# The sparse experts of the first layer: two fp32 products, each written as three passes in a rounded format

## What was changed

The weights, the tokens and the gated hidden values are each split into a high part, rounded to the F32R format by a ScalarE copy, and a low part, the rest, made by a VectorE subtraction and also stored as F32R. Each product becomes three matmuls on these parts (high by high, high by low, low by high). The weights are split once, ahead of the first unit; the tokens once per block, the gated values once per unit. The split gated values have three buffers, and the output product now runs two units behind the hidden product instead of one. Two steps of the norm on VectorE move to later units.

```diff
-                    pe.matmul(h_ps[:, i % 2, :], w1[:, e, :], src[:, cols], start=True, stop=True).then_inc(s_h, 1)
+                if e == 0:
+                    pe.wait_ge(s_shigh, b + 1)
+                    pe.wait_ge(s_slow, b + 1)
+                if i == 0: pe.wait_ge(s_wlow, 1)
+                pe.matmul(h_ps[:, i % 2, :], w1_high[:, e, :], src_high[:, cols], start=True, stop=False)
+                pe.matmul(h_ps[:, i % 2, :], w1_high[:, e, :], src_low[:, cols], start=False, stop=False)
+                pe.matmul(h_ps[:, i % 2, :], w1_low[:, e, :], src_high[:, cols], start=False, stop=True).then_inc(s_h, 1)
...
-                    pe.wait_ge(s_gated, i)
-                    pe.matmul(o_ps[:, b % 2, :], w2[:, e, :], gated[:, (i - 1) % 2, :], start=False, stop=(e == PAIRS - 1)).then_inc(s_used, 1)
+                if i == 0: pe.wait_ge(s_wlow, 2)
+                pe.wait_ge(s_glow, i + 1)
+                pe.matmul(o_ps[:, b % 2, :], w2_high[:, e, :], gated_high[:, i % 3, :], start=False, stop=False)
+                pe.matmul(o_ps[:, b % 2, :], w2_high[:, e, :], gated_low[:, i % 3, :], start=False, stop=False)
+                pe.matmul(o_ps[:, b % 2, :], w2_low[:, e, :], gated_high[:, i % 3, :], start=False, stop=(e == PAIRS - 1)).then_inc(s_used, 1)
...
+            for i in range(len(units) + 2):
+                if i < len(units): hidden_product(i)
+                if i >= 2: out_product(i - 2)
...
         @block.scalar
+            def high_tokens(b):
+                act.activation(src_high[:, b * QB:(b + 1) * QB], src[:, b * QB:(b + 1) * QB], ACT.Copy).then_inc(s_shigh, 1)
+            def high_gated(i):
+                act.wait_ge(s_gated, i + 1)
+                if i >= 3: act.wait_ge(s_used, i - 2)
+                act.activation(gated_high[:, i % 3, :], gated[:, i % 2, :], ACT.Copy).then_inc(s_ghigh, 1)
+            high_tokens(0)
+            act.activation(w1_high[:, :, :], w1[:, :, :], ACT.Copy).then_inc(s_whigh, 1)
+            act.activation(w2_high[:, :, :], w2[:, :, :], ACT.Copy).then_inc(s_whigh, 1)
             for i, (b, e) in enumerate(units):
                 act.wait_ge(s_h, i + 1)
                 if i >= 2: act.wait_ge(s_gated, i - 1)
                 act.activation(hidden[:, i % 2, :], h_ps[:, i % 2, :], ACT.Relu, bias=b1(e)).then_inc(s_relu, 1)
+                if i: high_gated(i - 1)
+                if e == 1 and b + 1 < NB: high_tokens(b + 1)
                 if b and e == 5: ln.normalise(act, b - 1)
                 if b and e == 7: ln.finish(act, b - 1)
+            high_gated(len(units) - 1)
...
         @block.vector
+            def low_gated(i):
+                dve.wait_ge(s_ghigh, i + 1)
+                if i >= 3: dve.wait_ge(s_used, i - 2)
+                dve.tensor_tensor(gated_low[:, i % 3, :], gated[:, i % 2, :], gated_high[:, i % 3, :].bitcast(F32), ALU.subtract).then_inc(s_glow, 1)
+            low_tokens(0)
+            dve.wait_ge(s_whigh, 1)
+            dve.tensor_tensor(w1_low[:, :, :], w1[:, :, :], w1_high[:, :, :].bitcast(F32), ALU.subtract).then_inc(s_wlow, 1)
+            dve.wait_ge(s_whigh, 2)
+            dve.tensor_tensor(w2_low[:, :, :], w2[:, :, :], w2_high[:, :, :].bitcast(F32), ALU.subtract).then_inc(s_wlow, 1)
             for i, (b, e) in enumerate(units):
                 dve.wait_ge(s_relu, i + 1)
                 dve.wait_ge(s_g, i + 1)
-                if i >= 2: dve.wait_ge(s_used, i - 1)
+                if i >= 2: dve.wait_ge(s_ghigh, i - 1)
+                if i >= 2: dve.wait_ge(s_glow, i - 1)
                 dve.tensor_tensor(gated[:, i % 2, :], hidden[:, i % 2, :], g_ps[:, i % 2, :], ALU.mult).then_inc(s_gated, 1)
-                if e == 1 and b: finish(dve, b - 1)
-                if e == 4 and b: ln.statistics(dve, b - 1)
+                if i: low_gated(i - 1)
+                if e == 2 and b + 1 < NB: low_tokens(b + 1)
+                if e == 3 and b: finish(dve, b - 1)
+                if e == 5 and b: ln.statistics(dve, b - 1)
+            low_gated(len(units) - 1)
```

More of the change, by code:

```diff
@@ L1329, in moe_ffn @@
         sem = c.semaphores.of(tag)
-        hidden = sb("hidden", [P, 2, QB]); gated = sb("gated", [P, 2, QB]); total = sb("total", [P, 2, QB])
+        hidden = sb("hidden", [P, 2, QB]); gated = sb("gated", [P, 2, QB]); short = lambda n, s: ctx.enter_context(nc.sbuf_tensor(tag + n, s, F32R))
+        w1_high = short("w1_high", [P, PAIRS, P]); w1_low = short("w1_low", [P, PAIRS, P]); w2_high = short("w2_high", [P, PAIRS, D]); w2_low = short("w2_low", [P, PAIRS, D])
+        src_high = short("src_high", [P, S]); src_low = short("src_low", [P, S]); gated_high = short("gated_high", [P, 3, QB]); gated_low = short("gated_low", [P, 3, QB])
+        total = sb("total", [P, 2, QB])
         h_ps = ctx.enter_context(nc.psum_tensor(tag + "h_ps", [P, 2, QB], F32))
@@ L1335, in moe_ffn @@
         s_total = sem("total_ready"); s_x = sem("x_ready")
+        s_whigh = sem("high_weights_ready"); s_wlow = sem("low_weights_ready"); s_shigh = sem("high_tokens_ready"); s_slow = sem("low_tokens_ready")
+        s_ghigh = sem("high_gated_ready"); s_glow = sem("low_gated_ready")
         units = [(b, e) for b in range(NB) for e in range(PAIRS)]
@@ L1341, in _, with hidden_product @@
         def _(pe):
[L1342 to L1346, removed]
-                    pe.matmul(h_ps[:, i % 2, :], w1[:, e, :], src[:, cols], start=True, stop=True).then_inc(s_h, 1)
[L1348 to L1355, removed]
-                    pe.wait_ge(s_gated, i)
-                    pe.matmul(o_ps[:, b % 2, :], w2[:, e, :], gated[:, (i - 1) % 2, :], start=False, stop=(e == PAIRS - 1)).then_inc(s_used, 1)
-                    if b and e == 3: ln.turn(pe, b - 1)
-                    if b and e == 6: ln.turn_back(pe, b - 1)
+            def hidden_product(i):
+                b, e = units[i]
+                cols = slice(b * QB, (b + 1) * QB)
+                if i >= 2: pe.wait_ge(s_relu, i - 1)
+                if e == 0:
[5 more added lines that the diff above has]
+                pe.matmul(h_ps[:, i % 2, :], w1_low[:, e, :], src_high[:, cols], start=False, stop=True).then_inc(s_h, 1)
+                if i >= 2: pe.wait_ge(s_gated, i - 1)
+                pe.matmul(g_ps[:, i % 2, :], c.pick_pair[0:48, e, :], rows_bf[:, cols], start=True, stop=True).then_inc(s_g, 1)
@@ new lines, in out_product @@
+            def out_product(i):
+                b, e = units[i]
+                if e == 0:
+                    if b >= 2: pe.wait_ge(s_total, b - 1)
+                    pe.matmul(o_ps[:, b % 2, :], b2_rows[:, :], rows[:, b * QB:(b + 1) * QB], start=True, stop=False)
+                if i == 0: pe.wait_ge(s_wlow, 2)
[3 more added lines that the diff above has]
+                pe.matmul(o_ps[:, b % 2, :], w2_low[:, e, :], gated_high[:, i % 3, :], start=False, stop=(e == PAIRS - 1)).then_inc(s_used, 1)
+                if b and e == 3: ln.turn(pe, b - 1)
+                if b and e == 6: ln.turn_back(pe, b - 1)
@@ L1383, in _, with low_tokens @@
         def _(dve):
+            def low_tokens(b):
+                cols = slice(b * QB, (b + 1) * QB)
+                dve.wait_ge(s_shigh, b + 1)
+                dve.tensor_tensor(src_low[:, cols], src[:, cols], src_high[:, cols].bitcast(F32), ALU.subtract).then_inc(s_slow, 1)
+            def low_gated(i):
[7 more added lines that the diff above has]
+            dve.tensor_tensor(w2_low[:, :, :], w2[:, :, :], w2_high[:, :, :].bitcast(F32), ALU.subtract).then_inc(s_wlow, 1)
             for i, (b, e) in enumerate(units):
```

## The computation

```python
def _moe_ffn(x, gate_w, w1, b1, w2, b2):      # EF = 16 experts, KF = 2, FH = 64, D = 128
    gates = _topk_gates(x @ gate_w, KF)       # zero for all but the two best experts
    h = jax.nn.relu(jnp.einsum('bsd,edh->bseh', x, w1) + b1)
    out = jnp.einsum('bseh,ehd,bse->bsd', h, w2, gates)
    return out + jnp.einsum('bse,ed->bsd', gates, b2)
```

## The kernel as it stood

| | |
|---|---|
| median of three runs | 1952.86 us (1948.09 to 1957.55) |
| the profiled execution: its own time, its span | 1959.53 us, 1957.7 us |
| mean granted TensorE clock, of full speed | 0.906 |
| first hidden product, end of the last output product of `moe_ffn` | 1188.88 us, 1270.89 us |
| TensorE busy from 1230 to 1250 us, granted clock | 20.00 of 20 us, 1.00 |
| VectorE, ScalarE busy in the same 20 us | 8.79 us, 7.85 us |
| granted clock from 1190 to 1210 us | 0.83 |
| Relu of a unit (ScalarE, 128x512 f32) | 0.69 us |
| copy of 128x512 f32 from SBUF on ScalarE (line 631, to bf16) | 0.63 us |

### One profiled run, no edit

How to read it: one execution, slowest core, us unless ns; L and a number is a source line. 1 busy time by engine, 2 the same in 40 slices (tenths; PEclk the granted TensorE clock), 3 DMA queues, 4 the chain that set the end, 5 groups by cost and what they waited for, 6 DMA issues and landing times. The chain is left out here.

```text
span 1957.7 us, 30764 instructions
## 1 busy us (share of the span) xinstructions
PE 1705.1 (87%) x10564; PEld 792.0 (40%) x10564; DVE 1263.8 (65%) x3381; ACT 1040.0 (53%) x1734; POOL 183.4 (9%) x282
## 2 busy tenths in 40 slices
PE   5489999999897779799999989947898989985997
PEld 3222322222433342588888543322232323233664
DVE  2478989898378328655555444446898989836233
ACT  4246767677354644355555442433576767743442
POOL 0200000000100010000000340020000000010563
PEclk9678999999898869999999988966898989996998
DMA  3311111100200030500000000032111110025112
GB/s 121 91 50 37 42 42 42 42 23 24 65 1 0 1 97 1 151 1 1 1 1 1 1 0 1 1 80 60 34 45 45 44 45 23 23 71 172 39 43 91
DMA packets 60768, 80.77 MB, mean 41 GB/s; under 512 B 13472, under 2 KB 41688, under 8 KB 60312
## 3 DMA queue, kind: packets, MB, share of 16 engines
q1 hardware_dynamic: 57256, 72.12, 12.1%
q0 software_dynamic: 2496, 5.14, 1.0%
q10 hardware_dynamic: 864, 1.57, 0.3%
HBM read 45.56 MB, written 35.56 MB: 41 GB/s over the span
## 5 line engine op out<-in xcount | busy, mean ns | idle before, releaser
L375 ACT ACTIVATE att_probs<-att_s 128x1024 f32<-128x1024 f32 (+3 forms) x640 | 538.6, 900 | 314.7 <-PE att_s L413 198.5
L335 DVE TENSOR_REDUCE att_pmax<-att_p 128x1 f32<-128x512 f32 x768 | 484.5, 683 | 69.3 <-PE att_p L400 64.8
L400 PE MATMUL att_p<-kb,qb 64*128 64x512 bf16 (+3 forms) x1280 | 360.0, 382 | 47.1 <-DVE att_pmax L335 25.5
L432 PE MATMUL att_acc<-att_probs,vb 128*9 128x512 f32 (+3 forms) x2560 | 324.1, 561 | 0.0
L413 PE MATMUL att_s<-qb,kb 64*128 64x512 bf16 (+3 forms) x1280 | 277.5, 376 | 36.7 <-DMA qb<-att_turned 31.6
L400 PEld LDWEIGHTS att_p<-kb,qb 64*128 64x128 bf16 x1280 | 97.2, 95 | 411.9 <-DVE att_pmax L335 229.8
L334 DVE CUSTOM_DVE_ANT_0 att_masked<-att_p,consts 128x128 bf16<-128x128 f32 (+3 forms) x512 | 232.2, 484 | 39.7 <-PE att_p L400 38.5
L1097 PE MATMUL moa_s_ps<-keys,queries 128*128 128x512 f32 (+3 forms) x352 | 133.4, 485 | 8.0 <-ACT moa_probs L1221 6.2
L1114 PEld LDWEIGHTS moa_acc<-values,moa_turned 128*128 128x128 f32 x1024 | 121.5, 192 | 11.6 <-issue 11.0
L1114 PE MATMUL moa_acc<-values,moa_turned 128*128 128x128 f32 x1024 | 124.8, 275 | 0.0
L1221 ACT ACTIVATE moa_probs<-moa_s_ps,moa_negmax 128x512 f32<-128x512 f32 x128 | 86.2, 685 | 49.1 <-DVE moa_negmax L1187 42.7
(11 more groups left out here) (313 smaller groups left out, 2230.7 us busy)
## 6 DMA issues: line engine op xcount, KB each, us to landing
o_parts<-att_o_sb SPq DMA_DIRECT2D x62, 256.0 KB, 2.4
band<-moa_turned SPq DMA_DIRECT2D x8, 512.0 KB, 4.2
exp_w_sb<-in_L_ffn_w SPq DMA_DIRECT2D x4, 1024.0 KB, 10.2
att_strips<-o_parts SPq DMA_DIRECT2D x12, 256.0 KB, 3.5
near<-band SPq DMA_DIRECT2D x16, 192.0 KB, 3.8
kb<-k_rows SPq DMA_DIRECT2D x28, 96.0 KB
qb<-q_rows SPq DMA_DIRECT2D x28, 96.0 KB
choice_rows<-in_empty_rows SPq DMA_DIRECT2D x1, 2515.5 KB, 10.6
```

The lines of the kernel that those rows point to most:

```text
L335: else: dve.tensor_reduce(place, p1[:, bank, 0:w], AX.X, ALU.max).then_inc(s_free, 1)
L375: act.activation(probs[:, x%N_PROBS, :, 0:w], s2[:, x%2, :, 0:w], ACT.Exp).then_inc(s_exp, 1)
L400: mm = pe.matmul(p1[:, bank, 0:w], qb[head(h), u, i*P:(i+1)*P], kb[head(h), u, k0:k0+w], start=True, stop=True)
L432: mm = pe.matmul(acc[strip:strip+HD+1, f:QB], vb[:, 2*n+h, t, :], probs[:, e%N_PROBS, h, 0:w], start=(t == 0 or (t == 1 and b > 0)), stop= ...
```

## Expected

TensorE was taken as the bound where the change acts, with VectorE above it per block afterwards. Savings of 10 us less 3 (start), 1.3 (drain) and 1 (rhythm) gave about 5, from 1953 to 1948; predicted 1947 us, range 1937 to 1960.

## Measured

The kernel now needs 0.66% more time.

The changed kernel takes 1966.3 us (median of five runs, 1961.3 to 1969.6) against 1955.5 us for the kernel before, a ratio of 1.0066 with a 95% interval of [1.0048, 1.0084]: slower by 0.66%, 9 to 16 us (the ratio is taken from all runs and isn't quite the quotient of the two medians). The two profiled executions lie only 1.8 us apart (spans 1957.7 and 1959.5 us), since the rest of the kernel differs by some microseconds from execution to execution, so the stage is measured by itself. Its marks are rows that all traces have: the end of the last gate-row copy ahead of it (line 914), the norm's last step of each block (line 554), and the first product of the next layer (line 603). The norm's marks are on ScalarE; in the first three blocks of the changed kernel they stand 2.6 to 3.5 us later than before for their own longer wait alone, at the stage's end they don't.

A forecast was written before the change was run, and what follows sets the result against it.

The forecast's parts named there:

- The pass costs 0.23 us: On TensorE, each short pass replacing part of an fp32 product was estimated at 0.23 us, taken from the bf16 product.
- the 1.7 of the forecast: TensorE time per steady unit, six short passes and the gate product: about 1.7 us instead of 2.23, 0.5 less.
- The way to slower: Short passes with their own weight load cost 0.32 us, unit stays 2.2 us, kernel about 1962; slower by over 0.5%: 0.16.
- The block takes 17.6 us: Per block of eight units, VectorE needs 17.6 us including waiting, against about 15.5 for TensorE and 19.6 before.
- The 2.5 us: Per block, VectorE idles about 2.5 us while the next Relu stands behind ScalarE's 1.50 us on the tokens.
- The late start costs 3 us: Ahead of the first product, copies and rests of tokens and w1 leave TensorE idle for 3 us.
- The first block saves 4 us: The first block, without normalisation, saves about 4 us; the other three about 2 us each.
- Lost rhythm costs 1 us: An allowance for lost rhythm, perhaps another 1 us, taken off the gain.
- The drain is longer by a copy and a subtraction, 1.3 us: At the stage's end, the drain gains a copy and a subtraction, 1.3 us.

## Looking back

### Why the prediction was wrong

The forecast was 1947 us, about the same or a little faster, with a range of 1937 to 1960. The kernel takes 1966.3, slower by 0.66% [0.48%, 0.84%].

**The main cause.** It lies in the sparse-expert stage, taken from the last gate-row copy ahead of it to the first product of the next layer: it takes 107.2 us instead of 91.5. TensorE has 10.9 us less work in it, but stands idle for 17.8 us more and loses 8.9 us more at half clock. 15.7 us of the idle time are ten waits for the subtraction in front of an output product; before there was one such wait, 0.9 us for the multiply. The change lets the output product run two units behind and lengthens the way to it by a ScalarE copy (0.63 us) and a VectorE subtraction (0.68 us), but leaves the norm's transposes behind the output products of the same pairs. They come a unit later, and ScalarE, whose next instruction needs the transposes back (those of the normed tokens), stands for them 14.2 us instead of 4.6, with the next Relu and copy queued behind.

With the transposes back one unit earlier and nothing else altered the stage fell from 107.2 to 98.9 us and the kernel from 1.0066 to 1.0034 of the time before. With the subtraction left out instead the stage fell to 95.3, with both to 93.1, so the two edits share 6.1 us. The late transposes alone, put into the fp32 kernel, cost nothing that can be measured (ratio 1.0005 [0.9982, 1.0028]; 19.8 and 18.8 us from block to block against 19.6). It takes both: late norm steps, and a chain so long that TensorE runs dry behind it.

The late transposes back are half of the loss, not all of it. From the second block on TensorE runs dry for 0.57, 2.65 and 1.75 us a block, and moving them took away the 1.75 alone. The 2.65 us stand behind ScalarE's wait for the norm's statistics (1.1 us in the second block, 2.42 in the next two, before none) and its 1.50 us on the tokens. Without the subtraction they shrank to 1.84. What remains of this wait was not taken away by any run.

**The pass costs 0.23 us: right.** The forecast took this time from two bf16 products in a row, and it is 0.23 from start to start in the changed kernel. The seven matmuls of a unit take 1.91 us; the 1.7 of the forecast left out that next to the bf16 product a start is 0.1 us later, which happens three times a unit. The way to slower that the forecast named, passes of 0.32 us, did not occur. The Trainium skill, "FP8 and Floating Point Precision", section "TensorE Precision Notes", says that a true fp32 product goes through the array in four passes. The traces agree: the fp32 product is 0.95 us from start to start, four times 0.24.

**The block takes 17.6 us: this step failed.** A block of eight units with the norm of the block before was to fall from 19.6 us to 17.6, the sum of VectorE's work and of 2.5 us in which it has nothing to do. It took 23.7 and 22.8, three to four more than before. The 2.5 us stand for the next Relu queued behind the norm's 1.50 us on ScalarE. That wait is there, and two more that the count left out are too. ScalarE waits up to 4.6 us a block for transposes that stand on TensorE behind output products. And it waits up to 2.42 us for the statistics, whose transposes stand behind an output product as well and which VectorE now makes a unit later; after that TensorE is dry for 2.65 us. The sum of one engine's work bounds the time from below only; the order in each engine's queue and what every head of a queue waits for was in the diff, and would have shown it. That TensorE could run dry at all followed from the forecast's own numbers, with VectorE above it.

**The late start costs 3 us: right.** The first product waits for the split tokens and weights, and starts 3.26 us behind the last gate-row copy instead of 0.30.

**The first block saves 4 us: too much.** On TensorE, from its first gate product to that of the second block, it takes 19.4 us instead of 21.2, so it saves 1.7. Eight units save 0.32 us each and not 0.5, and TensorE works at half clock for about 12 us there, before for 7, which is 2.7 us more lost.

**Lost rhythm costs 1 us: too small.** Over the stage half clock costs 12.9 us instead of 4.0. Yet the start with the low clock behind it isn't the main cause: with only the hidden product split the start was as late and TensorE worked at half clock for 10 us behind it, and the stage took 90.9 us. Splitting only one pair's weights brought the first product 1.3 us forward but left the stage at 107.1, as half clock then cost 1.7 us more.

**The drain is longer by a copy and a subtraction, 1.3 us: too small.** From the last Relu to the next layer it takes 18.3 us instead of 11.8. The last copy stands behind the norm's last step of the block before, which waited 3.73 us for its transposes, and the clock was at half from 1273.9 us on. With the transposes one unit earlier it was 15.1 us, without the subtraction as well 13.1.

**What the short form is worth.** With only the hidden product split, whose operands are not made anew in each unit, and the norm's steps where they were before, the kernel took 1951.2 us, 0.9981 [0.9963, 0.9999] of the time before: 1.3 us less from block to block, and no new stall. The loss comes with the output product, whose operand must be split on the chain, and with the delay and the norm's places that go with it.

Left open: a run that puts the norm's first transposes and its statistics a unit earlier as well was not made, so it isn't shown what that wait costs. With both edits the stage still takes 1.6 us more than before: idle time is 8.4 us more and half clock costs 4.2 more, against 10.9 us of work saved; how much of the low clock comes from which idle stretch is not shown.

### What to carry to other kernels

When a stage lengthens or delays one product, move everything that is keyed to its place in the queue by as much, above all steps of another task on which a third engine stands with work of its own behind. A wait of such an engine is free as long as the bottleneck has work enough to cover it, and the change that makes the bottleneck faster also takes that cover away: here the same late transposes cost nothing that could be measured with fp32 products, and 8 us with short ones. Split the operands that are constant over many units first; one that is made in each unit pays for its split in the chain.

### What the runs showed of the hardware

- A pass of 128x128 weights over 512 columns on F32R operands costs 0.23 us from start to start at full clock (0.43 at half), with a weight load of 0.19 us that is hidden under the pass before, also where two passes in a row use the same weights. It is recorded as f32.
- ScalarE writes 128x512 F32R from SBUF in 0.62 us and 128x1024 in 1.04; VectorE's subtraction takes 0.68 and 1.23.
- The clock was at one of two levels, granted 1.00 or 0.50, and fell behind idle TensorE: in the changed kernel it was at half from 1185 us, during the idle start, and again from 1250, behind 2.65 us of waiting. Not each such wait brings it down: with the transposes one unit earlier the same 2.65 us, up to 1250.6 us of that trace, left it at 1.00. The Trainium skill, "TensorE: Matmul & The Clock Gate", "What's actually happening", names the same two, 1.2 and 2.4 GHz. How long it stays low differs between runs of nearly the same order: 12 us of work at the start after the change, 13.5 with the shorter start, 7 in the kernel before, and none in the trace of the fp32 kernel with its transposes moved. So a microsecond won at such a place need not show.
